# Deeper rings for the degree count, source one-hots for sixteen tiles at once, and some target one-hots on ScalarE, in a two-layer graph convolution

## The diff under test

The rings of the count get eight buffers instead of five (block) and of four (signs); every sixth half instead of every fifth has its lane one-hots made by VectorE; the order of halves around a turn changes, as does the moment at which GpSimd makes the signs of the sort. Source one-hots are made for two batches with one instruction, in three buffers of sixteen tiles, from two index buffers of sixteen tiles. In layer one, ScalarE makes the target one-hots of the last two tiles of every odd batch, as relu(1 - |d - i|).

```diff
-LANES_BY_DVE = [n for n in range(HALVES) if n % 5 == 4]
-LANES_BY_ACT = [n for n in range(HALVES) if n % 5 != 4]
-BLOCK_BUFS, LANE_BUFS, STEP_BUFS = 5, 2, 4
-AT_ONCE, PER_STEP, PER_TURN = 8, (2,), 1
+LANES_BY_DVE = [n for n in range(HALVES) if n % 6 == 5]
+LANES_BY_ACT = [n for n in range(HALVES) if n % 6 != 5]
+BLOCK_BUFS, LANE_BUFS, STEP_BUFS = 8, 2, 8
+AT_ONCE, PER_STEP, PER_TURN, AHEAD_OF_TURN = 8, (2, 2, 2, 2, 2, 3), 0, 3
...
-SBUFS = 4
+SBUFS = 3
+RBUFS = 2
+PT = 2 * BT
+NP = -(-NB // 2)
...
+BY_SCALAR = 2
...
+        def act_tiles(layer, j):
+            return range(BT - BY_SCALAR, BT) if layer == 0 and j % 2 and j < NB - 1 else range(0)
...
             def sources_in(layer, p):
-                sp.wait_ge(s_ready, layer * NB + max(p - SBUFS + 1, 0) + FREE)
+                sp.wait_ge(s_ready, layer * NP + max(p - RBUFS + 1, 0) + FREE)
...
-                n = min(BT, GT * P - p * BT)
-                sp.dma_start(srow[:, p % SBUFS, 0:n * P],
-                             srel[p * BT:p * BT + n, :].rearrange("t e -> (t e)").rearrange("(a x) -> a x", a=1)
-                             .to_broadcast([P, n * P])).then_inc(srow_in[p % SBUFS], 16)
+                sp.dma_start(srow[:, p % RBUFS, :],
+                             srel[p * PT:(p + 1) * PT, :].rearrange("t e -> (t e)").rearrange("(a x) -> a x", a=1)
+                             .to_broadcast([P, PT * P])).then_inc(srow_in[p % RBUFS], 16)
...
-            pool.wait_ge(hist_oh, 1)
+            pool.wait_ge(hist_oh, AT_ONCE // 2 + 1)
             pool.iota(sgn_t[:, 6, :], pattern=[[0, P]], base=0, channel_multiplier=0,
...
             def lanes_before(n):
-                return HALVES if n >= LAST_TURN else BUILT[n] - 1
+                return HALVES if n >= LAST_TURN else min(BUILT[n] + AHEAD_OF_TURN, HALVES)
...
+            def target_one_hots(j):
+                tiles = act_tiles(0, j)
+                act.wait_ge(ymm, j + 1 - DEEP + FREE)
+                act.wait_ge(targets_ready, (j * BT + BT - 1) // P + 1)
+                for t in tiles:
+                    c = j * BT + t
+                    far = act.activation(dwin[:, j % DEEP, t, :], io_h[:, :], ACT.Abs, scale=-1.0, bias=dl[:, c:c + 1])
+                far.then_inc(d_far, 1)
+                act.wait_ge(d_far, act_made(j))
+                both = dwin[:, j % DEEP, BT - BY_SCALAR:BT, :]
+                act.activation(both, both, ACT.Relu, scale=-1.0, bias=onesf[:, P - 1:P]).then_inc(d_act, 1)
...
                             act.activation(grow[:, (layer * NB + j) % DEEP, h * 2 * ROW:(h + 1) * 2 * ROW],
                                            psum[HALF_BANK[layer][HB * j + h][0]][:, 0:2 * ROW],
                                            ACT.Copy).then_inc(evac, 1)
+                    if act_tiles(layer, j + 1):
+                        target_one_hots(j + 1)
...
                     pe.wait_ge(d_ready, layer * NB + j + 1)
+                    if act_tiles(layer, j):
+                        pe.wait_ge(d_act, act_made(j))
...
-            dve.wait_ge(iotas, 4 + SB - 6)
-            link(dve.tensor_scalar(sgn_t[:, 6, :], sgn_t[:, 6, :], odd[:, 0:1], None, ALU.add))
-            for sgn in (sgn_t[:, 6:7, :], sgn_l):
-                link(dve.tensor_scalar(sgn[:, :, :], sgn[:, :, :], 1.0, -2.0, ALU.is_equal, ALU.mult))
-                link(dve.tensor_scalar(sgn[:, :, :], sgn[:, :, :], 1.0, None, ALU.add))
             for n in range(AT_ONCE // 2, AT_ONCE):
                 one_hots(n)
...
+                if i == 16:
+                    signs()
...
                 def s_build(p):
...
-                    dve.tensor_scalar(s_oh[:, p % SBUFS, :], srow[:, p % SBUFS, :], rowf[:, 0:1], None, ALU.is_equal).then_inc(s_ready, 1)
+                    dve.tensor_scalar(s_oh[:, p % SBUFS, :], srow[:, p % RBUFS, :], rowf[:, 0:1], None, ALU.is_equal).then_inc(s_ready, 1)
...
-                    for c in range(j * BT, min((j + 1) * BT, ST)):
+                    for c in range(j * BT, min((j + 1) * BT, ST) - len(act_tiles(layer, j))):
                         made = dve.tensor_scalar(dwin[:, (layer * NB + j) % DEEP, c % BT, :], io_h[:, :], dl[:, c:c + 1], None, ALU.is_equal)
...
-                    if j + 1 < NB:
-                        s_build(j + 1)
+                    if j % 2 == 0 and j // 2 + 1 < NP:
+                        s_build(j // 2 + 1)
```

More of the change, by code:

```diff
@@ L174, in gcn_program @@
         keys_h = keys[:, :].bitcast(BF16)
-        s_oh = keys_h[:, 0:SBUFS * BT * P].rearrange("p (s e) -> p s e", s=SBUFS)
-        srow = keys_h[:, SBUFS * BT * P:2 * SBUFS * BT * P].bitcast(I16).rearrange("p (s e) -> p s e", s=SBUFS)
+        s_oh = keys_h[:, 0:SBUFS * PT * P].rearrange("p (s e) -> p s e", s=SBUFS)
+        srow = keys_h[:, SBUFS * PT * P:(SBUFS + RBUFS) * PT * P].bitcast(I16).rearrange("p (s e) -> p s e", s=RBUFS)
         k_e = sb("k_e", [P, COLS], F32)
@@ L186, in gcn_program @@
         iorep = sb("iorep", [P, BLOCKS, TT], BF16)
[L187 to L190, removed]
+        oh = sb("oh", [P, max(5 * BLOCKS * HH, DEEP * BT * SUP * P)], BF16)
+        grow_t = sb("grow_t", [P, max(4 * P * HH, DEEP * BT * ROW)], BF16)
+        steps_oh = [grow_t[:, n * P * HH:(n + 1) * P * HH] for n in range(4)]
+        block_oh = [oh[:, n * BLOCKS * HH:(n + 1) * BLOCKS * HH] for n in range(5)]
         LANES_AT = 4 * EC + LANE_BUFS * P * HH // 2
@@ L194, in gcn_program @@
         key_t = raw[:, LANES_AT:LANES_AT + ECOLS]
+        MORE_AT = LANES_AT + EC
+        more_blocks = raw[:, MORE_AT:MORE_AT + 3 * BLOCKS * HH // 2].bitcast(BF16)
+        block_oh += [more_blocks[:, n * BLOCKS * HH:(n + 1) * BLOCKS * HH] for n in range(3)]
         grow = grow_t[:, 0:DEEP * BT * ROW].rearrange("p (s e) -> p s e", s=DEEP)
@@ L198, in gcn_program @@
         ooh = sb("ooh", [P, OHRING, SUP * P], BF16)
+        for spare in (zring, ooh):
+            flat_spare = spare[:, :, :].rearrange("p n e -> p (n e)")
+            steps_oh += [flat_spare[:, n * P * HH:(n + 1) * P * HH] for n in range(2)]
         res = sb("res", [P, 2, BB * F], F32)
@@ L331, in gcn_program @@
         mini_out = sem("mini_out")
-        srow_in = [sem(f"srow_in{s}") for s in range(SBUFS)]
+        srow_in = [sem(f"srow_in{s}") for s in range(RBUFS)]
         s_ready = sem("s_ready")
@@ L336, in gcn_program @@
         d_ready = sem("d_ready")
+        d_far = sem("d_far")
+        d_act = sem("d_act")
         ymm = sem("ymm")
@@ L607, in gcn_program, with act_made @@
         ISSUED = [issued(layer) for layer in range(2)]
+        def act_tiles(layer, j):
+            return range(BT - BY_SCALAR, BT) if layer == 0 and j % 2 and j < NB - 1 else range(0)
+        def act_made(j):
+            return sum(len(act_tiles(0, b)) > 0 for b in range(j + 1))
         def units_at(layer, j):
@@ L745, in sources_in @@
             def sources_in(layer, p):
-                sp.wait_ge(s_ready, layer * NB + max(p - SBUFS + 1, 0) + FREE)
+                sp.wait_ge(s_ready, layer * NP + max(p - RBUFS + 1, 0) + FREE)
                 if layer == 0:
-                    sp.wait_ge(rel_out, 16 * (p * BT // P + 1))
-                n = min(BT, GT * P - p * BT)
-                sp.dma_start(srow[:, p % SBUFS, 0:n * P],
-                             srel[p * BT:p * BT + n, :].rearrange("t e -> (t e)").rearrange("(a x) -> a x", a=1)
-                             .to_broadcast([P, n * P])).then_inc(srow_in[p % SBUFS], 16)
+                    sp.wait_ge(rel_out, 16 * (p * PT // P + 1))
+                sp.dma_start(srow[:, p % RBUFS, :],
+                             srel[p * PT:(p + 1) * PT, :].rearrange("t e -> (t e)").rearrange("(a x) -> a x", a=1)
+                             .to_broadcast([P, PT * P])).then_inc(srow_in[p % RBUFS], 16)
             rel_store(0)
@@ L766, in _ @@
                         unit_out(layer, *unit)
-                    if layer == 0 or p >= SBUFS:
-                        sources_in(layer, p)
+                    if p % 2 == 0 and (layer == 0 or p // 2 >= RBUFS):
+                        sources_in(layer, p // 2)
                     if layer and p >= FILL_FROM and (p - FILL_FROM) % FILL_STEP == 0 and (p - FILL_FROM) // FILL_STEP <= FILLS:
@@ L774, in _ @@
                 if layer == 0:
-                    for p in range(SBUFS):
+                    for p in range(RBUFS):
                         sources_in(1, p)
@@ L994, in lanes @@
                         for t in range(HH):
-                            last_step = act.activation(steps_oh[:, s % STEP_BUFS, t * P:(t + 1) * P], colf[:, :], ACT.Sign,
+                            last_step = act.activation(steps_oh[s % STEP_BUFS][:, t * P:(t + 1) * P], colf[:, :], ACT.Sign,
                                                        bias=nlo[:, n * HH + t:n * HH + t + 1])
@@ L1117, in count_half @@
             def count_half(n):
-                blk = block_oh[:, n % BLOCK_BUFS, :].rearrange("p (s j t) -> p s j t", s=HH // TT, t=TT)
```

(34 more changed lines are left out.)

## What the kernel has to compute

```python
def gcn_conv(x, W, b, src, dst, n):          # n = 18750 nodes, 300000 edges
    h = x @ W
    deg = jnp.zeros((n,), h.dtype).at[dst].add(1.0) + 1.0
    dinv = jax.lax.rsqrt(deg)
    norm = dinv[src] * dinv[dst]
    agg = jax.ops.segment_sum(h[src] * norm[:, None], dst, num_segments=n)
    return agg + h * (dinv * dinv)[:, None] + b
h = gcn_conv(emb, W1, b1, src, dst, NTOKEN)      # 64 -> 128
nodes = gcn_conv(h, W2, b2, src, dst, NTOKEN)    # 128 -> 64
return nodes[input.reshape(-1)].reshape(b_, l_, NINP)   # 512 x 200 requests
```

## Baseline

| | before |
|---|---|
| median of 3 runs | 2952.67 us (2952.14 to 2952.69) |
| the profiled execution, its time | 2957.68 us |
| its span | 2955.9 us |
| VectorE busy | 2672.2 us, 90% of the span |
| TensorE busy (matmul) | 2166.1 us, 73% |
| ScalarE busy | 1913.9 us, 65% |
| GpSimd busy | 736.2 us, 25% |
| chain that ended last | DVE 45%, PE 44%, issue 5% |

### One profiled run, no edit

The page is one execution under the profiler, slowest core; times in us unless marked ns, Lnnn a source line. Parts: engine busy times, 40 slices in busy tenths (PEclk is TensorE's granted clock), DMA queues, the critical chain, the costliest instruction groups (busy, mean ns, idle before and its releaser), DMA issues.

```text
span 2955.9 us, 93772 instructions
## 1 busy us (share of the span) xinstructions
PE 2166.1 (73%) x36894; PEld 1793.7 (61%) x36895; DVE 2672.2 (90%) x8846; ACT 1913.9 (65%) x5195; POOL 736.2 (25%) x704
## 2 busy tenths in 40 slices
PE   2455555555561777777788888895999999999980
PEld 2445544444321666666677666674888888888870
DVE  9999999999987888888999999995999999999970
ACT  5878778878663764545466656664777776777760
POOL 2000000000000222222623333310313234545546
PEclk9556566665685888999899999997999999999995
DMA  4000000000023333333345555556667775555631
GB/s 105 1 1 1 1 1 1 1 1 1 22 64 42 109 96 92 93 99 93 78 100 115 123 122 121 119 129 183 163 208 208 212 205 157 139 140 141 141 101 20
DMA packets 226744, 276.99 MB, mean 94 GB/s; under 512 B 109050, under 2 KB 121834, under 8 KB 226044
## 3 DMA queue, kind: packets, MB, share of 16 engines
q1 hardware_dynamic: 203996, 243.55, 28.7%
q0 software_dynamic: 22304, 27.40, 6.9%
HBM read 219.15 MB, written 51.81 MB: 92 GB/s over the span
## 4 chain that ended last, share of the span: by engine, by line
DVE 45%; PE 44%; issue 5%; ACT 2%; POOL 2%; DMA 1%; SPq 1%; another core or an unknown queue 1%; DVEq 0%; POOLq 0%
PE ps L1318 23%; PE ps L1266 14%; DVE oh L1882 11%; DVE keys L1558 7%; DVE keys L1559 6%; DVE oh L1410 6%; PE ps L1202 3%; DVE keys L1808 2%; DVE keys L1576 1%; DVE keys L1577 1%; DVE arena L1410 1%; PE ps L1292 1%; DVE keys L1601 1%; DVE k_e L1650 1%; POOL out L868 1%
## 5 line engine op out<-in xcount | busy, mean ns | idle before, releaser
L1084 ACT ACTIVATE grow_t<-ps 128x384 bf16<-128x384 f32 x2744 | 1148.0, 497 | 706.7 <-PE ps L1266 636.0
L1882 DVE TENSOR_SCALAR oh<-io_h,dl 128x256 bf16<-128x256 int16 x5476 | 1167.2, 294 | 32.2 <-remote 15.2
L1318 PE MATMUL ps<-grow_t,oh 128*128 128x192 bf16 x10952 | 1083.8, 251 | 7.6 <-issue 5.5
L1318 PEld LDWEIGHTS ps<-grow_t,oh 128*128 128x128 bf16 x10952 | 900.3, 100 | 140.2 <-issue 118.0
L1266 PE MATMUL ps<-arena,keys 128*32 128x192 bf16 x21952 | 622.1, 252 | 191.6 <-DVE keys L1808 99.2
L1266 PEld LDWEIGHTS ps<-arena,keys 128*32 128x32 bf16 x21952 | 448.0, 98 | 325.9 <-issue 288.6
L995 ACT ACTIVATE grow_t<-colf,arena 128x128 bf16<-128x128 f32 x1888 | 555.2, 391 | 33.5 <-PE ps L1130 33.5
L907 POOL DMA_INDIRECT zring<-table,sidx x296 | 298.9, 1010 | 706.5 <-PE ps L1266 668.8
L1130 PE MATMUL ps<-oh,grow_t 128*128 128x147 bf16 x1888 | 244.0, 302 | 237.6 <-ACT grow_t L995 172.5
L1130 PEld LDWEIGHTS ps<-oh,grow_t 128*128 128x128 bf16 x1888 | 194.0, 129 | 283.4 <-issue 152.1
L1808 DVE TENSOR_SCALAR keys<-keys,rowf 128x1024 bf16<-128x1024 int16 x686 | 336.3, 490 | 25.1 <-DMA keys<-srel 7.6
(11 more groups left out here) (232 smaller groups left out, 1452.0 us busy)
## 6 DMA issues: line engine op xcount, KB each, us to landing
keys<-srel SPq DMA_DIRECT2D x686, 256.0 KB
out<-res SPq DMA_DIRECT2D x50, 512.0 KB
table<-arena SPq DMA_DIRECT2D x19, 384.0 KB, 2.8
table<-sgn_l SPq DMA_DIRECT2D x73, 96.0 KB
zring<-table,sidx POOLq DMA_INDIRECT x296
nodes<-arena SPq DMA_DIRECT2D x73, 64.0 KB
arena<-in_L_rec_edge_index SPq DMA_DIRECT2D x2, 1171.5 KB, 6.0
arena<-nodes,oidx POOLq DMA_INDIRECT x108
```

Source lines behind the costliest of these rows:

```text
L1084: act.activation(grow[:, (layer * NB + j) % DEEP, h * 2 * ROW:(h + 1) * 2 * ROW], psum[HALF_BANK[layer][HB * j + h][0]][:, 0:2 * ROW], ACT ...
L1318: mm = pe.matmul(sums(sl, k), dwin[:, (layer * NB + j) % DEEP, t, k * P:(k + 1) * P], grow[:, (layer * NB + j) % DEEP, t * ROW:(t + 1) * ROW],
L1882: made = dve.tensor_scalar(dwin[:, (layer * NB + j) % DEEP, c % BT, :], io_h[:, :], dl[:, c:c + 1], None, ALU.is_equal)
```

## Timing with the edit

| | before | changed |
|---|---|---|
| median | 2952.68 us (4 runs) | 2837.51 us (2835.28 to 2849.07, 4 runs) |
| profiled span | 2955.9 us | 2837.5 us |
| start of the first source comparison (count, sort and ranking are over) | 964.4 us | 920.0 us |
| from there until layer two's table has landed ("layer one") | 1103.3 us | 1033.0 us |
| from there to the end | 888.2 us | 884.5 us |

A forecast was written before the change was run, and what follows sets the result against it. VectorE was taken to bound counting, sorting and layer one, and TensorE layer two. 2952.7 less 36 us before layer one and 65 us in it gave about 2852 us, range 2815 to 2892.

The forecast's parts named there:

- Layer one as a whole: Layer one: less VectorE work and one wait fewer give 0.6 us a pair, 103 us at most, of which 65 kept.
- The count: Counting and sorting before layer one: savings of 20, 6 and 10 us on VectorE, sum 36 us.
- The deeper rings: Counting: deeper rings remove most of VectorE's 25.0 us of waits for TensorE, say 20.
- Nine fewer lane one-hots: Counting: nine fewer lane one-hots on VectorE, at about 0.74 us each, save 6 us.
- An instruction that took 11.01 us: VectorE at the keys, 2345 columns: would take 1.5 us once GpSimd's iotas start after the keys, saving 10 us.
- The source comparison in layer one: Layer one, VectorE: one comparison twice as wide costs 0.86 us instead of 0.98 for a pair, with one wait fewer.
- The target tiles on ScalarE: Layer one: two target tiles leave VectorE for ScalarE, saving VectorE 2 x 0.213 us for a pair of batches.
- evictions that come late: Layer one: ScalarE evicts in order, so some evictions come late; one reason to keep 65 of 103 us.
- a ScalarE that is full while it also ranks: First 28 batches of layer one: ScalarE, which also ranks there, is full; one reason to keep 65 of 103 us.
- ScalarE's price: Layer one: two activations of 256 and one of 512 cost ScalarE about 1.3 us for a pair of batches.
- Layer two unchanged: Layer two: stays as it was, because TensorE bounds it, busy 755.3 of 760 us.
- Slower by delayed evictions: Layer one: ScalarE's 1.3 us delay evictions in every pair; 3258 us at worst, about 3036 at half; slower had chance 0.05.

## Review

### Why the prediction was right, and which terms were off

The main cause of the result is that VectorE set the pace of two of the three stages, and the change took work and waits from it. Of the 118.4 us between the two traces, 44.4 come before layer one and 70.3 in layer one, where VectorE's busy time fell by 95.3 us. With the target one-hots back on VectorE alone layer one took 1063.6 instead of 1033.0 us, with source one-hots for eight tiles alone 1072.8: 30.6 and 39.8 us, together about the 70.3 (one trace for each). The forecast was 2852 us with 2815 to 2892; the time is 2837.5. Layer one as a whole was forecast at 65 us, from terms of 103 cut down by judgement, so that its sum came out at 70.3 is in part luck: the comparison gave 10 us more than its full term, and the target tiles less than half of theirs.

**The count: 36 us forecast, 44.4 measured.** The deeper rings were to remove 20 of 25.0 us of waits: all 25.0 went, and with deep rings and the old order of halves there was no wait for the count either. With the rings as deep as before, and all else of the change kept, 8.8 us were left; the new order of halves is the likely reason that 16 us were gone without deep rings, but it was not run alone. Nine fewer lane one-hots were to save 6 us: the busy time of VectorE's lane one-hots fell from 40.1 us (58 of them) to 33.5 (49), which is 6.6. An instruction that took 11.01 us was said to stall because of GpSimd's iotas, which write counting patterns, and to give 10 us: with the iotas early again it took 11.01 us and the one ahead of it 3.72, against 1.38 and 1.37, and the end of the stage came 12.3 us later. 25.0 + 6.6 + 12.3 is 43.9 of the 44.4. The Trainium skill, "SBUF — State Buffer", "Who interferes with whom", on the port pair that VectorE and GpSimd share, says that it is locked for a whole instruction and the other engine blocks, and that a `tensor_scalar` can take it while a `tensor_tensor` contends only with GpSimd's reads. The trace agrees: these two instructions, both `tensor_scalar`, lost 11.98 us beside the iotas, which read no data, and the `tensor_tensor` one-hots beside them kept their spacing of 0.68 us. The ports themselves are not in the trace. It shows further that the nine iotas are 1.9 us each and run back to back from 19.06 to 36.50 us, and that the instruction of 11.01 us lasted from 24.51 to 35.52, through more than five of them.

**The source comparison in layer one: 30 us forecast (0.12 us of work for a pair and a wait), 40 measured.** This term was mis-sized. The line was drawn through 0.213 us for 256 columns and 0.490 for 1024, but the first is the spacing of instructions that overlap their neighbours, and the second the length of one. The doubled instruction had a median of 745 ns against 476, so another 1024 columns cost 0.27 us and not 0.36; VectorE's busy time in layer one fell by 26 to 29 us by it, where 0.12 us for a pair, 21 in all, was forecast. Idle time fell too, by 11 to 14 us, where one wait fewer for a pair, some 9 us in all, was reckoned with. Before, TensorE's longest wait for VectorE in layer one was

```profile
...
PE ps L1266 <- DVE keys L1808: 99.2, 96, 10.1
...
```

for a source one-hot just behind the target ones. It fell to 5.9 us, as source one-hots now come a batch earlier, but most of it came back under another name: TensorE's waits for target one-hots grew from 13.0 to 57.2 us. Together they fell from 112.2 to 63.1 us in the changed kernel, and to 100.9 with the wider comparison and no target tiles on ScalarE.

**The target tiles on ScalarE: 73 us of VectorE's work at most, 30.6 us measured.** The forecast kept 65 of 103 us in all, so it had foreseen that a good part would be lost, and the two reasons that it gave (evictions that come late, and a ScalarE that is full while it also ranks) hold in part. VectorE did lose 66.2 us of work, but 35.6 came back as idle time: its waits for TensorE grew by 17 us, those for ScalarE by 8, and 10 more have a releaser that the trace does not identify. About 16 of the 35.6 are the first 29 batches, where ScalarE also ranks: it was busy 102.49 of 105 us, and without its target tiles there VectorE had 5.1 us more work and 15.8 less idle time, and layer one took 1022.3 us instead of 1033.0. ScalarE's price was put at 1.3 us for a pair and is 1.65: two activations of 256 columns took 0.93 and one of 512 0.72. The row of ScalarE that the forecast shows is another shape, 384 columns from PSUM every 0.418 us. The Trainium skill, "ScalarE: Activation LUTs", "What ACT_TABLE_LOAD costs", gives about 280 ns and 0.833 ns for a column for an activation whose bias is an operand with one value for each partition; an estimate by that is 0.49 us for 256 columns and 0.71 for 512, and the trace is near it, with means of 0.532 and 0.722. How the other 20 us divide between late evictions and TensorE's own work no run shows; at the end of layer one ScalarE was busy 92% of the time, beside VectorE's 97.8.

**Layer two unchanged.** It and the end took 884.5 us against 888.2; the kernels run here with the same layer two lie between 884.0 and 888.2, so the difference is within their spread. TensorE was busy 747 of 750 us there, and 18 us less of VectorE's work (775.6 to 757.7) made no difference.

**Slower by delayed evictions** was given 0.05. It did not come: the delay exists (TensorE waited 10.0 us for evictions in layer one, against 0.6 with all target one-hots on VectorE), but is smaller than what VectorE gave.

### What to carry to other kernels

Work taken from the engine that sets a stage's pace paid in full here where it vanished (40 us of gain for 29 us less work and 11 less waiting), and by half where it moved to an engine that serves the same pipeline (31 us for 66): merge first, and move only in batches in which the receiver has room. Look also for an instruction whose duration is far off its shape, here 11.01 us beside 1.38: starting the other engine's work 15 us later gave 12 us. Deeper rings had removed all waits of the count, so the new order of halves gained at most 1 us more: gains that aim at the same waits don't add.

### What the runs showed that was not expected

A `tensor_scalar` of 2345 columns took 11.01 us beside GpSimd's iotas and 1.38 without, twice to the hundredth, while `tensor_tensor` one-hots beside the same iotas kept following each other every 0.68 us. In the same code of layer one, the length varied by 14.5 us from one kernel to another (1033.0, 1033.5, 1037.5 and 1047.5 us in four traces), the longest with the lowest granted clock (0.847 over the whole trace, 0.855 to 0.857 in the others): a difference of 10 us in that stage cannot be read off one trace alone. It needs the clock, or, as for the first 29 batches (103.0 to 104.8 us in five traces with ScalarE's target tiles, 93.0 and 92.3 in two without), several traces that agree.
